# A four-layer block on one core: the ends of two attention layers interleaved with the fronts of their expert layers, and another order of pieces in layer 0's attention

## The edit

Seven edits, all of them in the order of work or in how a wait is met:

1. Layer 0's attention gets a class of its own, CausalAttention. In each batch the scores stand one place further ahead: S0 before P2, S1 before P3, S2 before mix3 of the batch before; S6 before ST1; mix1 before out and T3. VectorE's order follows (rope3 after max1's scan, made_dve and tail later). ScalarE copies ctx0 before the gate unit's exponentials.
2. At layer 0's end F0's gate and up products of chunk 0, first half, run between sums, spread0 and spread1, and its first logits before the last out. spread1 uses bank 6, and no longer waits for the first norm. VectorE does F0's gate_h(0) and low_h(0) before the reciprocal.
3. Layer 1 gets OpenAttention. The output projection of the first 256 tokens runs over batches 0 to 2 before mix2 and mix3, that of the second between sums and spread0; batch 3's share of both follows after the norms. F1 starts its first half after two tails; its logits and gate/up products are ordered as F3's. On ScalarE the last exponential (batch 3) stands before the gate unit's inverse. F1's first weight splits (four instructions each on ScalarE and POOL) move to the end of batch 2.
4. In F1 and F3 the gate products of chunk 2 run before chunk 0's down products; the gate product waits for the silu of the chunk before, silu_act for its product.
5. In F3 the routing weights of chunks 0 and 1 (one expert) no longer come back from DRAM: two matmuls with a row of ones (one_row) spread row 0 of c_t into banks 7 and 5; weigh_dve of chunk 0 reads the bank, and ScalarE copies it for chunk 1.
6. The output goes out in three DMAs: the first half of the tokens when it is done, then two of 128 rows by 512.
7. One memset for one_row at the start.

The core of the diff (the lists of the new classes set against the lists that they replace):

```diff
+        class CausalAttention(SoftmaxAttention):
+            def pe(self, pe):
...
                 for b in range(B):
                     if b:
                         self.scores_t_pe(pe, b - 1, 3)
                         self.mix_pe(pe, b - 1, 2)
-                    self.proj_pe(pe, b, 2)
                     self.scores_pe(pe, b, 0)
-                    self.proj_pe(pe, b, 3)
+                    self.proj_pe(pe, b, 2)
                     self.scores_pe(pe, b, 1)
+                    self.proj_pe(pe, b, 3)
+                    self.scores_pe(pe, b, 2)
                     if b:
                         self.mix_pe(pe, b - 1, 3)
-                    self.scores_pe(pe, b, 2)
                     self.turn_pe(pe, b, 0)
...
+                self.sums_pe(pe, B - 1)
+                F0.gate_pe(pe, 0, 0)
+                self.spread_pe(pe, B - 1, 0)
+                F0.up_pe(pe, 0, 0)
+                self.spread_pe(pe, B - 1, 1)
+                F0.logits_pe(pe, 0)
+                self.out_pe(pe, B - 1)
...
+        class OpenAttention(SoftmaxAttention):
+            def pe(self, pe):
...
                 self.scores_t_pe(pe, B - 1, 3)
+                self.out_pe(pe, 0, range(B - 1))
                 self.mix_pe(pe, B - 1, 2)
                 self.mix_pe(pe, B - 1, 3)
                 self.sums_pe(pe, B - 1)
+                self.out_pe(pe, 1, range(B - 1))
                 self.spread_pe(pe, B - 1, 0)
                 self.spread_pe(pe, B - 1, 1)
-                    for tb in range(B):
-                        self.out_pe(pe, tb, bank[tb], lambda b: work[:, b, tb * T:tb * T + T])
+                self.out_pe(pe, 0, (B - 1,))
+                self.out_pe(pe, 1, (B - 1,))
+                self.out_pe(pe, 2, range(B))
+                self.out_pe(pe, 3, range(B))
...
+            def act(self, act):
...
+                    if b + 1 == B:
+                        self.exp_act(act, b, 3)
                     self.inv_act(act, b, 1)
+                    if b == B - 2:
+                        for p in (0, 1):
+                            F1.split_gu_act(act, p)
+                            F1.split_d_act(act, p)
...
+            def first_weights_pe(self, pe):
+                pe.wait_ge(self.c_copied, 2 * self.k + 2)
+                for half in range(2):
+                    pe.matmul(bank[FIRST_BANKS[half]][:, :], one_row[0:1, :], c_t[0:1, half * HALF:half * HALF + HALF],
+                              start=True, stop=True).then_inc(first_mm, 1)
...
+                    L.gate_pe(pe, 2, 0)
+                    if L.name == "L3":
+                        L.first_weights_pe(pe)
+                    L.gate_pe(pe, 2, 1)
                     L.down_pe(pe, 0, 0)
+                    if L.name == "L3":
+                        pe.wait_ge(first_copied, 2)
                     L.down_pe(pe, 0, 1)
...
-            sp.dma_start(out, x[:, :, :]).then_inc(out_done, 16)
+            sp.wait_ge(F3.x_done, 10)
+            sp.dma_start(out[:, :, 0:HALF], x[:, :, 0:HALF]).then_inc(out_done, 16)
+            for m in range(KC):
+                sp.wait_ge(F3.x_done, 11 + m)
+                sp.dma_start(out[:, m, HALF:N], x[:, m, HALF:N]).then_inc(out_done, 16)
+            sp.wait_ge(out_done, 48)
```

560 lines of the change are left out of this document (349 added, 211 removed).

## The program it belongs to

```
x = x + attn_0(gate(x));  x = x + ffn_0(gate(x))    # causal softmax attention, 16 heads of 16, rotary
x = x + attn_1(gate(x));  x = x + ffn_1(gate(x))    # softmax attention, no mask
x = x + mixer(gate(x));   x = x + ternary_ffn(gate(x))
x = x + attn_3(gate(x));  x = x + ffn_3(gate(x))

scores = where(causal, q @ k.T, -inf)      # attn_0, with rotary q, k; attn_1: q @ k.T / 4, unmasked
attn   = softmax(scores) @ v
return attn @ w_out + b_out

c = routing weights of each token          # ffn_0: best 6 of 16, plus an expert that all tokens share
for each expert e:                         # ffn_1: the best of 8; ffn_3: 8 experts, threshold and fallback
    out += c[:, e] * ((silu(x @ gate_e) * (x @ up_e)) @ down_e)
```

## Baseline

| | us |
|---|---|
| median of 3 runs | 1159.04 (1155.05 to 1160.89) |
| profiled execution | 1156.18 |
| its span in the trace | 1154.5 |
| mean granted TensorE clock | 0.911 |
| PE busy | 966.0 (84%) |
| DVE busy | 845.0 (73%) |
| ACT busy | 477.3 (41%) |
| POOL busy | 226.2 (20%) |

### Profiler output for the unedited kernel

One profiled execution on the slowest core, in us unless ns is written; L12 is line 12 of the kernel. 1 busy time (PEld: TensorE's weight loads), 2 busy tenths in 40 slices (PEclk: granted clock), 3 DMA queues, 4 the chain that ended last, 5 costly groups with the idle time before them and its releaser, 6 DMA issues.

```text
span 1154.5 us, 14826 instructions
## 1 busy us (share of the span) xinstructions
PE 966.0 (84%) x5552; PEld 706.6 (61%) x5552; DVE 845.0 (73%) x1387; ACT 477.3 (41%) x722; POOL 226.2 (20%) x259
## 2 busy tenths in 40 slices
PE   2788887799998988798986889995677888679997
PEld 2456555587876866555653767752346666558886
DVE  7778864549999996778784389978866899644444
ACT  3234334343534433355444234333534656423332
POOL 5113112122323230000101022300001222312220
PEclk9789999799999999889897899996868999979999
DMA  6000000223433321000000133231000000123331
GB/s 235 1 1 1 1 1 1 91 85 100 146 101 131 116 83 46 1 1 1 1 1 1 64 107 109 82 110 64 0 28 27 1 1 1 28 87 116 110 118 64
DMA packets 21155, 65.35 MB, mean 57 GB/s; under 512 B 3648, under 2 KB 4672, under 8 KB 20064
## 3 DMA queue, kind: packets, MB, share of 16 engines
q1 hardware_dynamic: 21088, 64.45, 17.1%
HBM read 61.68 MB, written 2.76 MB: 56 GB/s over the span
## 4 chain that ended last, share of the span: by engine, by line
PE 50%; DVE 33%; issue 9%; ACT 5%; DMA 1%; POOL 0%; DVEq 0%; SPq 0%; ACTq 0%
PE bank L1489 8%; PE bank L1490 7%; PE bank L1491 7%; PE bank L570 5%; DVE wkv_y L185 3%; PE bank L596 3%; PE bank L675 3%; DVE wkv_y L236 3%; DVE act_lo L1793 3%; DVE bank L1779 2%; DVE bank L1788 2%; PE bank L578 2%; DVE wkv_y L187 2%; PE bank L655 2%; PE bank L628 2%
## 5 line engine op out<-in xcount | busy, mean ns | idle before, releaser
L1489 PE MATMUL bank<-h_hi,w_gu_hi 128*128 128x512 f32 x416 | 169.1, 407 | 25.9 <-DVE act_lo L1793 21.4
L1490 PE MATMUL bank<-h_hi,w_gu_lo 128*128 128x512 f32 x416 | 165.2, 397 | 0.0
L1491 PE MATMUL bank<-h_lo,w_gu_hi 128*128 128x512 f32 x416 | 165.1, 397 | 0.0
L1601 ACT ACTIVATE act_s<-bank 128x512 f32<-128x512 f32 x104 | 62.0, 598 | 242.3 <-PE bank L1491 242.2
L1779 DVE TENSOR_TENSOR bank<-bank,c_rows 128x512 f32<-128x512 f32 x94 | 65.0, 692 | 85.4 <-PE bank L1491 85.4
L1489 PEld LDWEIGHTS bank<-h_hi,w_gu_hi 128*128 128x128 f32 x416 | 80.0, 192 | 53.4 <-DVE act_lo L1793 32.3
L769 ACT ACTIVATE probs<-bank 128x1536 f32<-128x1536 f32 (+1 forms) x32 | 53.1, 1660 | 112.9 <-PE bank L628 104.3
L1718 POOL TENSOR_TENSOR w_d_lo<-w_raw,w_d_hi 128x256 fp32r<-128x256 f32 x52 | 40.4, 777 | 296.6 <-ACT w_d_hi L1597 296.6
L1489 PE MATMUL bank<-act_hi,w_d_hi 128*128 128x512 f32 x208 | 83.9, 404 | 12.7 <-DVE act_lo L1793 12.3
L1713 POOL TENSOR_TENSOR w_gu_lo<-w_raw,w_gu_hi 128x512 fp32r<-128x512 f32 x52 | 71.2, 1370 | 99.7 <-ACT w_gu_hi L1592 99.7
L1491 PEld LDWEIGHTS bank<-h_lo,w_gu_hi 128*128 128x128 f32 x416 | 79.9, 192 | 17.5
(11 more groups left out here) (330 smaller groups left out, 1903.0 us busy)
## 6 DMA issues: line engine op xcount, KB each, us to landing
w_raw<-in_L_w SPq DMA_DIRECT2D x52, 384.0 KB, 3.1
c_rows<-c_L SPq DMA_DIRECT2D x28, 512.0 KB, 3.7
w_attn<-in_L_w_attn SPq DMA_DIRECT2D x3, 1280.0 KB, 6.1
c_rows<-c_L SPq DMA_DIRECT2D x6, 448.0 KB, 3.5
c_rows<-c_L SPq DMA_DIRECT2D x6, 384.0 KB, 3.4
c_rows<-c_L SPq DMA_DIRECT2D x6, 320.0 KB, 3.7
w_out<-in_L_w_out SPq DMA_DIRECT2D x3, 512.0 KB, 7.2
c_rows<-c_L SPq DMA_DIRECT2D x6, 256.0 KB, 3.7
```

What stands on the lines that cost most here:

```text
L1489: pe.matmul(o, w_hi, r_hi, start=start, stop=False)
L1490: pe.matmul(o, w_lo, r_hi, start=False, stop=False)
L1491: return pe.matmul(o, w_hi, r_lo, start=False, stop=stop)
L1601: act.activation(act_s[:, half, :], bank[2 * half][:, :], ACT.Silu).then_inc(self.silu, 1)
```

## Measured

New time over old: 0.9573, so faster.

Four runs of the changed kernel gave 1102.86 to 1110.41 us, median 1106.34, beside 1157.05 for the kernel before on the same chip: a ratio of 0.9573, 95% interval 0.9534 to 0.9611. The forecast was 1116, range 1102 to 1132. The direction and the range held; the gain was 50.7 us by the medians where 40 was forecast. The two profiled executions are 46.7 apart (1156.18 and 1109.45), their spans 47.5 (1154.5 and 1107.0).

A forecast was written before the change was run, and what follows sets the result against it. No single engine was taken as the bound: TensorE's work is half the last-ending chain, VectorE's a third. Gains of 10 + 2.5 + 19 + 7.4 + 1 = 39.9 us from 1156.2 gave 1116 us, range 1102 to 1132.

The forecast's parts named there:

- Layer 0's passes: Layer 0's attention: P3's wait goes and the maxima's shrinks, 2.5 us in each of four passes, 10; ends 0 and 17.
- What is late next: Layer 0's passes: VectorE's own list is late next, so waits at T2, T3, sums and spread1, 3.0 us together, stay.
- Layer 0's end: From sums to F0's routing: F0's products and logits fill waits, 2.5 us gained; ends 4 lost and 6 gained.
- the low clock of the rival: Behind layer 0's last out and in F1's front: low clock takes back the fillers, about 1127 us; chance 0.15.
- Layer 1: Layer 1's end and F1's front: out 12.8 earlier, front 8.1, splits cost 1.7, taken as 19 us; ends 12 and 22.
- F3: F3's front: of the 8.23 us wait for routing weights 3.7 go, with drawn work and clock 7.4; ends 4 and 9.
- within 5 us: F3's front, sign of being right: the first down product follows the transposes within 5 us, without a long wait.
- Output: Output in three DMAs: the smaller last piece lands sooner, 1 us gained; ends nothing and 2.9.
- layer 0's list changes nothing: Rival, layer 0's passes: VectorE's chain sets the pass, waits only move, 10 us is missing, 1126; chance 0.12.
- layer 1 gives only 12: Rival, layer 1: ScalarE's splits delay batch 3, moved outs push mix2 and mix3 back, 12 us gained, 1123; chance 0.10.
- More comes back: Rival: layer 0's passes give 17 us and its end 6, the rest as forecast, 1106; chance 0.09.
- The slower case: Rival, layer 0's passes: many short gaps bring 1.2 GHz through the passes, 80 us added, 1196; chance 0.04.

The follow-up runs named there:

- e1: Changed kernel with layer 0's passes back in the old order on TensorE, VectorE and ScalarE: 1127.37 us, 0.9777 of the kernel before.
- e11: Changed kernel with only S0 to S2 ahead in layer 0's passes, the rest of the pass mostly in the old order: 1112.02 us, 0.9638 of the kernel before.
- e3: Changed kernel with F1's first weight splits moved behind the last context copy: 1106.59 us, 0.9589 of the kernel before.
- e5: Changed kernel with F0's up product and first logits moved behind layer 0's last out: 1102.38 us, 0.9525 of the kernel before.
- e7: Changed kernel with layer 1's output projection over batches 0 to 2 of the first two quarters behind the norms again: 1114.83 us, 0.9630 of the kernel before.
- e2: Changed kernel with layer 0's end in the old order, spread1 still without its wait: 1104.49 us, 0.9565 of the kernel before.
- e6: Changed kernel with P2 and P3 ahead of S0 and S1 again on TensorE in layer 0's passes: 1121.86 us, 0.9731 of the kernel before.

## Afterwards

### Why the prediction was right, and where it was off

The total missed by 10 us, 1116 for 1106.34, and the passes of layer 0 alone missed by 12. The other items came within 1.5 us of their forecasts in the profile of the change.

**Layer 0's passes: 10 forecast, 22.2 measured (a and b), beyond the upper end of 17.** The walk of the waits was right: 2.5 a pass forecast, 2.7 measured in the last pass, P3's wait gone, T3's and spread1's left. The step that failed is the sum 4 × 2.5 with its upper end of 17: it priced waits and left TensorE's own duration as it was. The busy time of the four stretches in a and b fell from 31.7 + 39.7 + 38.3 + 36.7 to 28.6 + 35.1 + 34.8 + 34.8 us, 13 us in all, for the same work and mix1 of the last batch on top, which now stands ahead of T3. Idle time gave the other 9, near the 10 forecast. The earlier trace rows had the granted clock of the last pass beside its length, but it was the best of the four. "What is late next" was also off in one point: T2's wait went, and one of 0.7 at spread0 came.

**Layer 0's end: 2.5 forecast, 1.5 measured in the profile of the change** (c: 46.2 to 44.7), 2.8 to 3.2 in the five others with c at 42.9 to 43.4. The 0.9 us of mix1, now ahead of T3, are part of c's fall in all but e1 and e11; e1, with the old passes and the new end, gives 3.2 without it. The step that failed is "TensorE works without a pause from sums on". TensorE waits 2.32 us for POOL's low part of F0's first weights, whose place in the lists I had read for F1 only. That wait hardly shows against the forecast, which counted from the end of sums in the kernel before; there sums took 3.78 us at the low clock and ended 10.9 us after T3, and the gate product now starts at 10.6. Out ended 1.7 us earlier against T3, 2.0 forecast. What was lost came behind it. The wait of 3.3 ahead of the second logits came as forecast, 3.32, and with it the low clock of the rival, 0.50 for 196 to 205.5, which the prediction had also named as a sign of being wrong. The second logits started 2.8 us earlier than before, but took 3.60 us instead of 1.85. gate(1,0) came 0.6 us earlier against the last ST3 (2.4 in e3), where 2.5 was forecast. The Trainium skill ("TensorE: Matmul & The Clock Gate", the section on HAM oscillation) describes a wait between bursts of matmuls that sends the clock down, so that the next burst starts cold. The changed kernel's rows agree, but e5, with a gap of 0.25, was granted a low clock there too (0.57 from 195.6 to 203.3). So that gap is not needed for the low clock there, and its cause stays open.

**Layer 1: 19 forecast, 20.5 measured** (e 22.4 less, d 1.9 more; 19.0 in the second profile of the changed kernel). Out ended 14.5 us earlier against the last T3, 12.8 forecast, and F1's front gave the other 7.9, 8.1 forecast. The splits were priced at 1.7; their wait is 1.90, and the half clock behind it makes it 1.9 to 3.4. e7 puts 8.1 us on the moved out pieces alone, where the sum had 5.8 for the matmuls and a share of 3.3 for the clock. Two of the stated ends do not follow from the sum: 19.2 less 3.3 and 4.75 is 11.2, not 12, and with the splits at nothing it is 20.9, not 22.

**F3: 7.4 forecast, 6.2 to 6.8 measured**, which is 137.3 to 129.8 or 130.5 from the copies to the end, less 0.7 for the output. The first down product starts 5.81 us after the transposes; the steps as forecast gave 5.6 (1025.76 − 3.7 − 1016.5), so the "within 5 us" among the signs did not fit the prediction's own sum. **Chunk 2's gate product in F1: nothing**, as forecast (from F1's first down product to the ternary layer 90.5 us in both). **Output: 1 forecast, 0.7 measured** (from the start of the last addition to x to the end 5.6 us before, 4.9 now); the last pieces landed 3.0 us after their issue against 3.9.

**The rivals.** The low clock behind layer 0's last out did come, but the price stayed within what the fillers brought: e2, without them, has c at 47.3. That layer 0's list changes nothing is out by e1, and that layer 1 gives only 12 by its 19.0 to 20.5. "More comes back" named 1106, the measured time, but by 17 in layer 0's passes and 6 at its end, where the runs gave 22.2 and 1.5 to 3.2: it met the number and not the parts. The slower case is out: the clock in the last two passes was 1.00 in all nine profiles of the new order. Why this order keeps the clock stays open: in these two passes e6 kept it with more waits, and e11 lost it with as many.

### What to carry to other kernels

A wait can cost its length and a slow stretch behind it as well: price both, from the same instruction's duration in a stretch at either clock, and give the slow stretch a range of its own. The sum of the waits did not tell whether it comes: 6.3 us of waits in a pass went with the full clock (e6), 3.7 with 0.92 (e11) and 3.7 with 1.00 (the change). Nor did one wait's length: 1.9 us ahead of P3 kept the full clock in e6's last passes of layer 0, and the same 1.9 in layer 1 was followed by half of it. A slow stretch ahead of an input that is late anyway can cost nothing, as at layer 0's end. When work is moved ahead to fill a gap, follow every input of it, the splits on the side engines too, up to where they are issued.

### What was not expected of the hardware

The same list gave the same granted clock over layer 0's last two passes in profile after profile (1.00 in the nine with the new passes, where b repeats to 0.6 us; b repeats to 0.3 in the two with the old ones). Other stretches did not repeat: c took 42.9 to 44.7 us with one and the same list of layer 0's end, and f 248.1 to 254.7 us for the same instructions. e6 was granted 1.00 in a pass with 6.3 us of waits, e11 0.92 with 3.7. And a broadcast of 512 columns from one partition took 0.99 us a half (1.98 for the two), where the estimate from 128-partition matmuls was 0.9.
